# Few-token experts in one group of 512 slots, their steps spread over nine passes, and stores in another order

**Profile.** One profiled execution on the slowest core, in us unless ns is written; L12 is line 12 of the kernel. 1 busy time (PEld: TensorE's weight loads), 2 busy tenths in 40 slices (PEclk: granted clock), 3 DMA queues, 4 the chain that ended last, 5 costly groups with the idle time before them and its releaser, 6 DMA issues.

```text
span 380.5 us, 5345 instructions
## 1 busy us (share of the span) xinstructions
PE 292.7 (77%) x1378; PEld 212.8 (56%) x1378; DVE 274.6 (72%) x817; ACT 170.1 (45%) x370; POOL 195.8 (51%) x212
## 2 busy tenths in 40 slices
PE   8878669868646997583978686099968999939993
PEld 4667558756535655462745564036745777617661
DVE  4776896966864688789699785023969999929664
ACT  1356665647435673231344264013623665514461
POOL 4133265653356445371399471225785868837450
PEclk9999998989955999896899699579989999997998
DMA  4477568563972169921197292310640939465224
GB/s 125 155 172 184 155 116 222 104 174 116 193 186 61 33 145 199 208 54 31 40 216 216 76 224 82 89 42 0 150 107 7 214 84 187 112 136 156 73 84 138
DMA packets 50813, 48.21 MB, mean 127 GB/s; under 512 B 15296, under 2 KB 46176, under 8 KB 48736
## 3 DMA queue, kind: packets, MB, share of 16 engines
q1 hardware_dynamic: 49888, 44.47, 48.7%
q0 software_dynamic: 896, 3.41, 3.0%
HBM read 36.18 MB, written 17.98 MB: 142 GB/s over the span
## 4 chain that ended last, share of the span: by engine, by line
PE 29%; DMA 15%; issue 14%; DVE 14%; POOL 12%; ACT 9%; SPq 4%; POOLq 1%; ACTq 0%; DVEq 0%
POOL weighted L691 7%; DMA tab<-xn 6%; PE bank L1103 4%; ACT hid_hi L865 3%; PE bank L1105 3%; PE bank L1104 3%; DVE hidden L1462 3%; PE bank L1123 2%; DMA rare_dram<-up_sb 2%; DMA x_dram<-wmod_sb,index 2%; ACT xn L788 2%; PE bank L1199 2%; ACT probs L815 2%; DVE hid_lo L1467 2%; POOL x_dram L753 1%
## 5 line engine op out<-in xcount | busy, mean ns | idle before, releaser
L691 POOL TENSOR_TENSOR weighted<-silu,comb_b 128x512 f32<-128x512 f32 x64 | 84.2, 1317 | 63.6 <-ACT silu L850 63.3
L1467 DVE TENSOR_TENSOR hid_lo<-hidden,hid_hi 128x512 fp32r<-128x512 f32 x58 | 67.3, 1160 | 18.6 <-ACT hid_hi L865 14.6
L1103 PE MATMUL bank<-h_hi,gu_lo 128*128 128x512 f32 x144 | 66.6, 463 | 16.9 <-DVE hidden L1462 14.2
L850 ACT ACTIVATE silu<-bank 128x512 f32<-128x512 f32 x72 | 43.1, 598 | 52.4 <-PE bank L1105 51.9
L865 ACT CAST hid_hi<-hidden 128x512 fp32r<-128x512 f32 x58 | 36.0, 620 | 52.2 <-DVE hidden L1462 52.1
L1105 PE MATMUL bank<-h_hi,gu_hi 128*128 128x512 f32 x144 | 59.1, 411 | 0.0
L1104 PE MATMUL bank<-h_lo,gu_hi 128*128 128x512 f32 x144 | 59.0, 410 | 0.0
L1462 DVE TENSOR_TENSOR hidden<-bank,weighted 128x512 f32<-128x512 f32 x64 | 43.6, 681 | 18.9 <-POOL weighted L691 18.7
L1103 PEld LDWEIGHTS bank<-h_hi,gu_lo 128*128 128x128 f32 x144 | 28.8, 200 | 33.1 <-DVE hidden L1462 15.1
L1474 DVE TENSOR_TENSOR acc<-bank,acc 128x512 f32<-128x512 f32 x66 | 44.6, 677 | 0.1
L625 POOL TENSOR_TENSOR rstd<-var_eps,half_neg 128x4 f32<-128x4 f32 x16 | 16.3, 1017 | 41.3 <-DVE var_eps L1334 41.2
(11 more groups left out here) (301 smaller groups left out, 595.8 us busy)
## 6 DMA issues: line engine op xcount, KB each, us to landing
comb_b<-comb_dram SPq DMA_DIRECT2D x32, 512.0 KB, 6.7
tab<-mod_dram SPq DMA_DIRECT2D x16, 384.0 KB, 7.3
x_all<-x SPq DMA_DIRECT2D x8, 256.0 KB, 6.8
tab<-x_all SPq DMA_DIRECT2D x8, 256.0 KB, 2.3
x_dram<-x_all SPq DMA_DIRECT2D x8, 256.0 KB, 3.1
tab<-xn SPq DMA_DIRECT2D x8, 256.0 KB, 7.7
x_all<-x_dram SPq DMA_DIRECT2D x8, 256.0 KB, 5.4
out<-y_both SPq DMA_DIRECT2D x8, 256.0 KB, 2.3
```

Of the source, the lines that this page charges most:

```text
L691: nc.gpsimd.tensor_tensor(weighted[c % 2][:], silu[c % 2][:], comb_b[u][:, chunk_cols(c)], ALU.mult).then_inc(weighted_done, 1)
L850: nc.scalar.activation(silu[c % 2][:], gate_ps[c % 2][:], ACT.Silu).then_inc(silu_done, 1)
L1103: nc.tensor.matmul(dst[:], gu_lo[u][:, half, :], hi, start=True, stop=False)
L1467: v.tensor_tensor(hid_lo[c % 2][:], hidden[c % 2][:], hid_hi[c % 2][:], ALU.subtract).then_inc(low_done, 1)
```

**Starting point.**

- median of 3 runs: 385.34 us (384.37 to 385.58)
- the profiled execution, its span: 382.32 us, 380.5 us
- TensorE matmul busy (PE): 292.7 us, 77%
- VectorE busy (DVE): 274.6 us, 72%
- ScalarE busy (ACT): 170.1 us, 45%
- GpSimd busy (POOL): 195.8 us, 51%
- weighting instructions of GpSimd: 64, eight to a pass, the first at 146.1 us
- granted clock of TensorE, mean: 0.907 of full speed

**Computes.**

```python
h = layernorm(x) * (1 + ca) + sa
x = x + ga * attention(h, Wk, Wq, Wv)                    # causal, one head
h = layernorm(x) * (1 + cb) + sb
scores = sigmoid(h @ gate_w.T) + gate_bias
masked = scores * mask_of_top(4, scores.reshape(T, 8, 8).max(-1))
topk_w, topk_i = top_k(masked, 6); topk_w /= topk_w.sum(-1) + 1e-8
comb = scatter(topk_i, topk_w)                           # T x 64
routed = sum_e comb[:, e] * ((silu(h @ eg[e].T) * (h @ eu[e].T)) @ ed[e].T)
shared = (silu(h @ sg.T) * (h @ su.T)) @ sd.T
out = x + gb * (shared + routed)
```

**Change tried.** The second tier is gone: up to eight experts in 512 slots go the short way, the others through passes. There are three tail passes (nine passes after the shared one, for eight). Ranks and lists move from the shared pass into the first pass; tables, gathers, rows and scatters move to later passes; the few-token experts run ahead of the eighth pass, in four units; the table of the second pass's experts comes with that of the first. Each chunk's stores go normalised rows first, then x, combination weights and, last, modulation rows.

```diff
-STATIC_PASSES, TAIL_PASSES = 4, 2
+STATIC_PASSES, TAIL_PASSES, FIRST = 4, 3, 4
 FIXED = 2 * (STATIC_PASSES + TAIL_PASSES)
-MAX_LOOPS = -(-(E + 2 - FIXED) // 4)
+MAX_LOOPS = -(-(E + FIRST - FIXED) // 4)
 LIST = FIXED + 4 * MAX_LOOPS
 
 
 COMB_BEFORE = {1: NC_ - 2, 4: NC_ - 1}
-FIRST_AT, FULL_AT = 1, 6
+FIRST_AT = 1
 
 
 NT = TOKENS // P
-SLOTS = 2 * CT
+SLOTS = CT
 SB_ = SLOTS // P
-RARE1, RARE = 8, 10
+RARE = 8
 RPAIRS = RARE // 2
-RUNITS = RPAIRS + 1
 RW = 32
+RH = SLOTS // RW
 ROW_XN, ROW_COMB, ROW_CB, ROW_SB, ROW_GB, ROW_X2 = 0, D, D + E, 2 * D + E, 3 * D + E, 4 * D + E
 ROW = 5 * D + E
 CONSTS = 14
 SPLIT_AT = 3
+ROWS_OUT, FINAL = 7, 8
+GATHER_AT = ((2, 2), (2, 6), (2, 7), (3, 0))
+SCATTER_AT = ((ROWS_OUT, 2), (ROWS_OUT, 6), (ROWS_OUT, 7), (FINAL, 0))
...
+            def store_mod_rows(c):
...
             for i in range(NC_ + 2):
+                if 1 <= i <= NC_:
+                    store_xn(i - 1)
                 if i < NC_:
                     store_x2(i)
+                if i >= 3:
+                    store_comb_rows(i - 3)
+                    store_comb(i - 3)
+                if i < NC_:
+                    store_mod_rows(i)
                 if i == 3:
                     sp.wait_ge(acc_zero, 1)
                     sp.dma_start(tab[TOKENS:TOKENS + P, :], acc[:, FP32_STEPS * CT:FP32_STEPS * CT + ROW]
                                  ).then_inc(pad_rows_out, 16)
-                if 1 <= i <= NC_:
-                    store_xn(i - 1)
-                if i >= 3:
-                    store_comb_rows(i - 3)
-                    store_comb(i - 3)
...
-            def load_rare_comb(h):
-
-                w = slice(CT * h, CT * (h + 1))
-                sp.wait_ge(rare_combT_done, h + 1)
-                sp.dma_start(rare_dram[0:E, w], rare_combT[h]).then_inc(rare_comb_out[h], 16)
-                sp.wait_ge(rare_comb_out[h], 16)
+            def load_rare_comb():
+
+                sp.wait_ge(rare_combT_done, 1)
+                sp.dma_start(rare_dram[0:E, :], rare_combT).then_inc(rare_comb_out, 16)
+                sp.wait_ge(rare_comb_out, 16)
                 sp.wait_ge(rare_zero_out, 16)
-                for r in range(RARE if h == 0 else 2):
-                    r = r if h == 0 else RARE - 2 + r
-                    e, k, half = sp.value_load(rare_list[0:1, r:r + 1], min_val=0, max_val=E), r // 2, INTER * (r % 2)
-                    sp.dma_start(rare_b[k][h][half:half + INTER, :],
-                                 rare_dram[bass.ds(e, 1), w].broadcast_to([INTER, CT])).then_inc(rare_b_in[h], 16)
+                for r in range(RARE):
+                    e, half = sp.value_load(rare_list[0:1, r:r + 1], min_val=0, max_val=E), INTER * (r % 2)
+                    sp.dma_start(rare_b[r // 2][half:half + INTER, :],
+                                 rare_dram[bass.ds(e, 1), :].broadcast_to([INTER, CT])).then_inc(rare_b_in, 16)
...
+            load_pass(1, 0, experts_of([first_pairs[0:1, k:k + 1] for k in range(2, 4)]))
             sp.wait_ge(tables_done, 1)
-            load_pass(1, 0)
+            load_pass(2, 1)
             load_rare_weights()
-            load_pass(2, 1)
             load_pass(3, 0)
-            load_rare_comb(0)
-            load_rare_comb(1)
             last = sp.value_load(ends[0:1, 0:1], min_val=STATIC_PASSES + 2, max_val=STATIC_PASSES + 2 * MAX_LOOPS)
             with sp.Fori(STATIC_PASSES, last, 2) as q:
                 load_pass(q, 1)
                 load_pass(q + 1, 0)
+            load_rare_comb()
             load_pass(last, 1)
             load_pass(last + 1, 0)
+            load_pass(last + 2, 1)
...
-                    if isinstance(at, int) and at == NC_ and c >= 2:
-                        gather(c - 2)
-                    if isinstance(at, int) and at == 2 * NC_ and c < 2:
-                        gather(NC_ - 2 + c)
-                    if isinstance(at, int) and at == 3 * NC_:
-                        if c == 4 or c == 5:
-                            rare_result(c - 4)
-                        if c >= 5:
-                            scatter(c - 5)
-                    if in_tail and c < SB_ - 3:
-                        scatter(c + 3)
+                    if (stage, c) in GATHER_AT:
+                        gather(GATHER_AT.index((stage, c)))
+                    if stage == ROWS_OUT and c == 2:
+                        rare_result()
+                    if (stage, c) in SCATTER_AT:
+                        scatter(SCATTER_AT.index((stage, c)))
...
-            weight_pass(0, 1)
-            weight_pass(NC_, 0)
-            weight_pass(2 * NC_, 1)
-            for j in range(RUNITS):
-                rare_weight(j)
-            weight_pass(3 * NC_, 0)
+            weight_pass(0, 1, 0)
+            weight_pass(NC_, 0, 1)
+            weight_pass(2 * NC_, 1, 2)
+            weight_pass(3 * NC_, 0, 3)
             last = pool.value_load(ends[0:1, 1:2], min_val=(STATIC_PASSES + 2) * NC_,
                                    max_val=(STATIC_PASSES + 2 * MAX_LOOPS) * NC_)
             with pool.Fori(STATIC_PASSES * NC_, last, 2 * NC_) as at:
                 weight_pass(at, 1)
                 weight_pass(at + NC_, 0)
-            weight_pass(last, 1, in_tail=True)
-            weight_pass(last + NC_, 0, has_next=False)
+            weight_pass(last, 1)
+            for j in range(RPAIRS):
+                rare_weight(j)
+            weight_pass(last + NC_, 0, ROWS_OUT)
+            weight_pass(last + 2 * NC_, 1, FINAL, has_next=False)
...
+            def expert_pass(at, u, stage=None):
 
                 for c in range(NC_):
-                    if isinstance(at, int) and at == 3 * NC_ and c < 2:
-                        pe.wait_ge(rare_hidden, RUNITS - 1 + c)
-                    gate_up(at, u, c)
+                    if stage == ROWS_OUT and c < 2:
+                        pe.wait_ge(rare_hidden, RPAIRS - 1 + c)
+                    gate_up(at, u, c, stage is not None and stage < ROWS_OUT)
                     down(at, u, c - 2)
-                    if isinstance(at, int):
-                        rare_products(at // NC_, c)
-
-            def rare_products(q, c):
-
-                if q == 0 and c == 0:
+                    rare_products(stage, c)
+
+            def rare_products(stage, c):
+
+                if stage == 0 and c == 5:
...
+                if stage == 2 and c == 0:
                     pe.wait_ge(hot_done, 1)
                     for t in range(NT):
                         ins = nc.tensor.matmul(index_ps, hot_low[:, t, :], hot_high[:, t, :, :].rearrange("p k w -> p (k w)"),
                                                start=t == 0, stop=t == NT - 1)
                     ins.then_inc(index_mm, 1)
...
+                if stage == 3 and c == 3:
+                    pe.wait_ge(rare_h, 1)
                     for k in range(TPC):
-                        ins = nc.tensor.transpose(rare_ps[h][:, k * P:(k + 1) * P], rows[TPC * h + k][:, 0:D], ident[:])
+                        ins = nc.tensor.transpose(rare_ps[:, k * P:(k + 1) * P], rows[k][:, 0:D], ident[:])
                     ins.then_inc(rareT_mm, 1)
...
+                if stage == ROWS_OUT and c == 0:
+                    rare_down(RPAIRS - 1)
+                if stage == ROWS_OUT and c == 1:
+                    pe.wait_ge(rare_sum_done, 1)
                     for k in range(TPC):
-                        ins = nc.tensor.transpose(rare_ps[h][:, k * P:(k + 1) * P], sum_r[h][:, k * P:(k + 1) * P], ident[:])
+                        ins = nc.tensor.transpose(rare_ps[:, k * P:(k + 1) * P], sum_r[:, k * P:(k + 1) * P], ident[:])
                     ins.then_inc(rare_sum_mm, 1)
...
+                if stage == 1 and c == 0:
                     dve.wait_ge(code_copied, 1)
-                    v.tensor_scalar(rare_list[:], rare_list_ps, float(E), None, ALU.add).then_inc(rare_known, 1)
                     v.tensor_tensor(chosen[:], chosen[:], code_row[:].unsqueeze(1).broadcast_to([P, NT, E]),
                                     ALU.mult).then_inc(member_step, 1)
-                if q == 0 and c == 1:
+                if stage == 1 and c == 1:
                     dve.wait_ge(member_step, 1)
-                    v.tensor_reduce(member[:], chosen[:], AX_X, ALU.max).then_inc(member_step, 1)
-                    dve.wait_ge(member_step, 2)
-                    v.tensor_scalar(tier_in[:, 0:NT], member[:], 2.0, None, ALU.is_equal)
-                    v.tensor_scalar(tier_in[:, NT:], member[:], 1.0, None, ALU.is_equal).then_inc(member_done, 1)
-                if q == 0 and c == 5:
+                    v.tensor_reduce(member[:], chosen[:], AX_X, ALU.max).then_inc(member_done, 1)
...
+                if stage == 3 and c == 1:
+                    dve.wait_ge(gathered, 16 * SB_)
+                    v.tensor_tensor(rows0[:, :, 0:D], rows0[:, :, 0:D], rows0[:, :, ROW_CB:ROW_CB + D],
+                                    ALU.mult).then_inc(rare_scaled, 1)
+                if stage == 3 and c == 2:
```

(167 more changed lines are left out.)

253 lines of the change are left out of this document (85 added, 168 removed).

**Outcome.** Run time went down by 5.2%.

The kernel with the change takes 367.2 us (median of 4 runs, 362.5 to 368.9) against 385.5 us before in the same session (384.4 to 388.2): ratio 0.948, 95% interval 0.937 to 0.958. It is faster, but by less than forecast (355 us), and 0.8 us inside the upper end of the range of 339 to 368 us. In most kernels here some executions ran one to a few per cent longer, mostly at a lower granted clock; the ratios leave them out, the medians count them, and two of the profiled executions (the one with the old store order and the one of the last experiment) are such.

A forecast was written before the change was run, and what follows sets the result against it. The prediction took PE as the bound, with DVE nearly full, in passes of about 17.0 us. It summed 385.3 + 17 - 29 - 7 - 9 = 357 us, lowered to 355 us for possibly high stall estimates, range 339 to 368.

The forecast's parts named there:

- this term at -9 us: Attention stage: normalised rows stored ahead of the broadcast rows land in time for ScalarE, which waited 10.9 us; about -9 us.
- +17 us for a ninth pass: Expert passes: nine passes for eight, the added one at the length of an undisturbed pass; +17 us.
- Taking ranks and lists out of the shared pass: Shared pass: taking the ranks out of it is worth about -7 us.
- the sum of the passes: All passes: stalls and few-token work take 59 us after the change for 88 before; -29 us.
- 6 for the ranks: Passes after the change: the ranks still cost 6 us.
- 10 for tables: Passes after the change: the tables still cost 10 us.
- 5 for index and gathers: Passes after the change: the index and four gathers cost 5 us.
- 8 for the gathered rows: Passes after the change: scaling and turning the rows, with a wait for the last gather, costs 8 us.
- 5 for results: Passes after the change: the results cost 5 us.
- The forecast's rival: Passes: stalls only move, to pass two, pass three and the last, giving back some 30 us; 387 us, chance of slower 0.05.
- late list: Passes after the change: a late list of experts costs 3 us; the rival had it holding up pass two.
- the late scatters and the reload: Passes after the change: late scatters and the reload behind them cost 5 us.

The follow-up runs named there:

- the last experiment: The changed kernel with the few-token experts' round trip through DRAM put between the eighth pass's weights and its combination weights: 357.5 us, ratio 0.922.

**Why the direction was right and the gain was overestimated.**

The main cause of the measured gain is the order of stores in the attention stage. With the new order alone in the old kernel the time fell from 386.8 to 372.0 us (ratio 0.964): the stores that others wait for, the normalised rows first, no longer stand behind the modulation rows and x. With everything but the new order the ratio was 0.985; the whole change went from 385.5 to 367.2 us (0.948). The forecast had this term at -9 us, read from ScalarE's 10.9 us of waits for the stores of normalised rows. The attention stage got 10.7 us shorter. The term was named rightly and was somewhat low: GpSimd's 14.0 us of waits for the stores of combination weights, now 2.8 us, were not counted, nor was the clock. From 45 us to the shared pass it was granted at 0.93 for 0.85 before, and PE was busy there for 51.3 us for 57.6. How these divide the gap isn't shown. With the old order put back in the changed kernel the first pass of experts began 13 us later.

The forecast's +17 us for a ninth pass was right within what was measured. Two passes more in the kernel before cost 31.6 us by the medians (interval 27 to 36) and 16.8 us each in the trace, with PE busy throughout.

Taking ranks and lists out of the shared pass was put at -7 us and gave 2.7 us (21.6 to 18.9 us). PE was busy for 18.9 of the 21.6 us before, at the full granted clock of 1.00, so no more than 2.7 us of idle time was there to win; the estimate went past that bound. The work then stands in the first pass, which took 25.7 us for 28.0 before, as other steps had left it.

The step that failed is the sum of the passes: stalls and few-token work were put at 59 us after the change for 88 before, net -12 with the added pass. Over quiet passes of 16.8 us they came to 71.3 us for 89.5, and the passes got only 1.4 us shorter. The missing 10.6 us come from one stall of 11.6 us that the forecast did not have. The few-token experts' combination weights make a trip through DRAM. In the order in which SyncE issues all these transfers it was placed behind 2 MB of broadcasts and ahead of the seventh pass's weights. Its write landed after 10.3 us, its row loads took 9 us to issue, the weights came late for ScalarE to split them, PE stood 8.0 us behind ScalarE, and the sixth pass took 28.4 us instead of 16.8. With the trip between the weights and the combination weights of the eighth pass its write landed in 3.5 us, the sixth pass took 16.9 us, the seventh with the units stayed at 27.1, and the kernel took 357.5 us (0.922). With only the next weights put ahead of the trip the stall moved one pass on and the kernel took 368.6 us; with the trip behind all of the eighth pass's loads GpSimd stood 13.9 us ahead of the first few-token unit and it took 371.7 us. The forecast's rival said that stalls would only move; it looked for them in the list, the fourth gather and the scatters, and not in SyncE's order.

The forecast also took 2 us off its sum of 357 because its stall estimates might be too high; in sum they were too low. That 367.2 us still lies inside the range, by 0.8 us, owes something to the stores being worth more than their 9 us.

That the trip waits its turn agrees with the Trainium skill, page "DMA: Bandwidth & Descriptors", section "Queues, rings and completion order": "On each SDMA engine descriptors are consumed in ring order". Here 128 KB took 10.3 us when issued right behind 2 MB and 3.5 us when issued some 8 us after such broadcasts. The same page, section "Two DMAs through the same engine are not ordered", has the issuing engine wait for the first transfer's semaphore before it issues one that depends on it; that wait is SyncE's 9.7 us between the write and the row loads, and no run here went without it.

The single terms, against a quiet pass of 16.8 us: the first pass 8.9 over (put at 6 for the ranks), the second 10.4 (10 for tables), the third 14.0 (5 for index and gathers), the fourth 6.2 (8 for the gathered rows), few-token units and the seventh pass 10.4 (13), the eighth 7.3 (5 for results), the last 2.5 (4). Apart from the sixth pass, the third was the worst: it was 30.8 us long (before 55.8 us together with the few-token units), at a granted clock of 0.83, and PE waited 4.1 us at its start for DVE's tables. No late list (put at 3 us) held up the second pass, and the late scatters and the reload, put at 5 us, left no wait that shows. Without the sixth pass these terms come to 59.7 us, next to the 59 of the forecast, but by luck: 14 us of misses in the first, third and eighth pass are made up for by terms that were too high or didn't come.

The description of the kernel before speaks of five few-token units in the kernel before; its profile has six of their weighting instructions, since the last pair ran over both halves of the slots. The four units now are two fewer. The forecast names the late scatter's 6.5 us among the losses of the second and third pass and the few-token experts; it stands at 340 us, in the seventh pass, and the sum of 88 us over all passes isn't touched by that.

Left open: how much of the passes' gain comes from having half the slots, and how much from spreading the steps. No run had the old placement with one tier. Nor was GpSimd's wait for the combination weights told apart from ScalarE's for the normalised rows: the new order moved both stores at once.

**What to carry to other kernels.**

When one engine issues all transfers in program order, read its timeline as a schedule: a store that others wait for goes ahead of bulk broadcasts of the same turn, and a write that is awaited before its reload goes where neither bulk is ahead of it nor the next stage's weights behind it. Here the stall moved one pass on when only its neighbours were swapped, so look one stage further before calling one removed. An estimate of what leaves a stage can't be more than the idle time there of the engine that bounds it.

**What was not expected of the hardware.**

The landing time of a transfer depended far more on what had been issued just ahead of it than on its size. The write of 128 KB took 10.3 and 9.6 us right behind 2 MB of broadcasts and 3.5 us some 8 us after them. The stores of normalised rows, 256 KB each, had a median of 7.7 us right behind 768 KB of modulation rows and 512 KB of x, and 4.2 us when issued ahead of those of the same turn. Row loads of 128 KB took about 1.2 us each to issue, with the expert's number read from memory for each, so eight of them held SyncE for 9 us, nearly as long as the write they waited for. The granted clock followed the stalls: in the sixth pass it was 1.00 up to the standstill of 8.0 us on PE (2.4 GHz), and 0.66 (a mean of stretches at 2.4 and at 1.2 GHz) in the 10.1 us behind it, where PE was busy for 9.9 us; in the same pass once the trip was moved it was 1.00 throughout.
